# The last layer's scores of four heads in one call, and a new order of four engine programs

### What is the reference?

```python
x = _layernorm(x + _L0_gnn_ref(x, adj, L0_gnn_W, L0_gnn_a), axis=-1)          # attention, 8 heads
x = _layernorm(x + _L1_gnn_ref(x, adj, L1_gnn_W, L1_gnn_a), axis=-1)          # attention, 1 head, elu
x = _layernorm(x + _L2_gnn_ref(x, nodemask, adj, ...), axis=-1)               # relational convolution
x = _layernorm(x + _L3_gnn_ref(x, adj, Wq, Wk, Wv, Wo, bo), axis=-1)          # attention, 4 heads
...
# _L3_gnn_ref
scores = jnp.einsum('bhne,bhme->bhnm', Q, K) * scale
scores = jnp.where(mask, scores, -jnp.inf)
attn = jax.nn.softmax(scores, axis=-1)
heads = jnp.einsum('bhnm,bhme->bhne', attn, V)
concat = heads.transpose(0, 2, 1, 3).reshape(...)
return concat @ Wo.T + bo
```

### What does the change do?

`scores` makes all four heads of a tile in one call, four matmuls to four groups of rows one after another; it waits for all four exponentials of the tile before, and raises its semaphore by 2 at the end. The order of the calls in the four programs is new in all layers. Among the moves: on GpSimd `load_adj` (1 MB) stands behind the first `values` call and `load_adjtb` stands far later; on VectorE `end.terms` stands ahead of the first `l3.finish`, and `end.combine` ahead of the last two `normalize` calls; TensorE's warming calls (`awake`) are spread otherwise. The layers' semaphores are now cleared after the last wait for the stores, and the barrier behind the layers is left out unless the general path is taken.

```diff
-    def scores(self, pe, n, u):
+    def scores(self, pe, n):
 
         E, s = self.E, self.s
-        heads = (2 * u, 2 * u + 1)
-        if n == 0 and u == 0:
-            pe.wait_ge(self.l2.s["v"], 3)
+        if n == 0:
+            pe.wait_ge(self.l2.s["v"], T)
             pe.wait_ge(self.l2.s["y_out"], 3)
-        if n == 0 and u == 1:
-            pe.wait_ge(self.l2.s["v"], T)
-        need(pe, s["p"], self.H * (n - 1) + 2 * u + 2)
+        need(pe, s["p"], self.H * n)
         pe.wait_ge(s["qt"], n + 1)
         pe.wait_ge(s["kt"], n + 1)
         for g in range(NG):
             c = slice(g * N, (g + 1) * N)
-            for h in heads:
+            for h in range(self.H):
                 r = slice(h * E, (h + 1) * E)
                 ins = self.nc.tensor.matmul(self.S[h][:, c], self.kt[r, n % 2, c], self.qt[r, n % 2, c], start=True, stop=True, skip_group_check=True)
-        ins.then_inc(s["s"], 1)
+        ins.then_inc(s["s"], 2)
...
         def _(pool):
-            l0.set_parts(pool, 0); const.set_idle(pool); data.load_adj(pool); l0.set_parts(pool, 1); l0.values(pool, nc.gpsimd, 0)
...
+            const.set_idle(pool); l0.set_parts(pool, 0); l0.set_parts(pool, 1); l0.set_parts(pool, 2); l0.values(pool, nc.gpsimd, 0)
+            data.load_adj(pool); l0.high(pool, nc.gpsimd, 1); l0.low(pool, nc.gpsimd, 1); l0.values(pool, nc.gpsimd, 1)
...
+            l1.residual(pool, 3); r2.root_pool(pool, 0); r1.root_pool(pool, 3); data.load_adjtb(pool); l3.biased(pool, 0)
+            r2.root_pool(pool, 1); l3.biased(pool, 1); r2.root_pool(pool, 2); l3.mask(pool, nc.gpsimd, 0, 0)
+            l3.mask(pool, nc.gpsimd, 0, 1); r2.root_pool(pool, 3); l3.mask(pool, nc.gpsimd, 1, 0); l3.mask(pool, nc.gpsimd, 1, 1)
+            l3.mask(pool, nc.gpsimd, 2, 0); l3.biased(pool, 2); l3.biased(pool, 3); l3.mask(pool, nc.gpsimd, 2, 1)
+            l3.mask(pool, nc.gpsimd, 3, 0); l3.mask(pool, nc.gpsimd, 3, 1)
...
         def _(dve):
...
-            r3.normalize(dve, 3, 1, 2); end.terms(dve); end.combine(dve); end.decide(dve)
...
+            l3.mask(dve, nc.vector, 1, 2); l3.mask(dve, nc.vector, 1, 3); end.terms(dve); l3.finish(dve, 0, 0, 2)
...
+            end.combine(dve); r3.normalize(dve, 3, 0, 1); r3.normalize(dve, 3, 1, 2); end.decide(dve)
...
         def _(pe):
...
-            l2.transpose_x(pe, 3); l3.keys(pe, 0); l3.queries(pe, 0); l2.hidden(pe, 3); l3.transpose_x(pe, 1); l3.scores(pe, 0, 0)
-            l3.scores(pe, 0, 1); l2.gather(pe, 3); l3.queries(pe, 1); l3.keys(pe, 1); l3.vals(pe, 0); l3.scores(pe, 1, 0)
-            l3.denominators(pe, 0); l3.transpose_x(pe, 2); l3.scores(pe, 1, 1); l3.attend(pe, 0); l3.vals(pe, 1); l3.keys(pe, 2)
...
+            const.awake(pe, 0); const.product0(pe); const.awake(pe, 2); l0.hidden(pe, 0, 0); l0.hidden(pe, 0, 1); const.awake(pe, 3)
+            const.awake(pe, 1); l0.top_row(pe, 0); l0.top_column(pe, 0); const.awake(pe, 4); l0.hidden(pe, 1, 0)
...
+            l2.gather(pe, 2); l2.transpose_x(pe, 3); l3.keys(pe, 0); l2.hidden(pe, 3); l3.queries(pe, 0); l3.transpose_x(pe, 1)
+            l3.scores(pe, 0); l3.keys(pe, 1); l2.gather(pe, 3); l3.vals(pe, 0); l3.queries(pe, 1); l3.transpose_x(pe, 2)
+            l3.denominators(pe, 0); l3.attend(pe, 0); l3.scores(pe, 1); l3.keys(pe, 2); l3.vals(pe, 1); l3.queries(pe, 2)
+            l3.project(pe, 0, 0, 2); l3.scores(pe, 2); l3.denominators(pe, 1); l3.transpose_x(pe, 3); l3.attend(pe, 1)
...
-            nc.clear_and_free_semaphores(sems)
+            return sems
+
+        def closed(f, *args):
+
+            nc.clear_and_free_semaphores(phase(f, *args))
             nc.all_engine_barrier()
 
         Constants.tiles(sb, k)
-        phase(layers, pb, k, c, data, rec1, adjbad, rsum, rall, flag, stored, out_ngd)
+        sems = phase(layers, pb, k, c, data, rec1, adjbad, rsum, rall, flag, stored, out_ngd)
 
         some = nc.values_load(flag[0:1, 0:1], min_val=0, max_val=1)
         with nc.If(some > 0):
             nc.sync.wait_ge(stored, 16 * (T + 1))
+            held = nc.snapshot_sems()
+            nc.clear_and_free_semaphores(sems)
             nc.all_engine_barrier()
...
         nc.gpsimd.wait_ge(stored, 16 * (T + 1))
-        nc.clear_and_free_semaphores([stored])
+        nc.clear_and_free_semaphores(sems + [stored])
```

More of the change, by code:

```diff
@@ L1203, in _ @@
[L1203 to L1207, removed]
@@ new lines, in _ @@
+            l0.high(pool, nc.gpsimd, 2); l0.low(pool, nc.gpsimd, 2); l0.values(pool, nc.gpsimd, 2); l0.set_parts(pool, 3)
+            l0.high(pool, nc.gpsimd, 3); l0.divide(pool, nc.gpsimd, 0); l0.low(pool, nc.gpsimd, 3); l0.residual(pool, nc.gpsimd, 0)
+            l0.values(pool, nc.gpsimd, 3); l0.divide(pool, nc.gpsimd, 1); l0.residual(pool, nc.gpsimd, 1)
+            l0.divide(pool, nc.gpsimd, 2); l0.residual(pool, nc.gpsimd, 2); l0.residual(pool, nc.gpsimd, 3); l1.residual(pool, 0)
+            r1.root_pool(pool, 0); l1.residual(pool, 1); l1.residual(pool, 2); r1.root_pool(pool, 1); r1.root_pool(pool, 2)
@@ L1218, in _ @@
[L1218 to L1239, removed]
@@ L1240, in _ @@
-            l3.exps(act, 2, 1); l3.copy_k(act, 3); l3.exps(act, 2, 2); l3.exps(act, 2, 3); l3.copy_q(act, 3)
-            r3.normalize_act(act, 0); l3.copy_v(act, 2); l3.exps(act, 3, 0); l3.exps(act, 3, 1); l3.exps(act, 3, 2)
-            l3.exps(act, 3, 3); l3.reciprocals(act, 2); l3.copy_v(act, 3); r3.root_act(act, 1); l3.reciprocals(act, 3, 0, 1)
+            l0.copy_shift(act, 0); l0.factors(act, 0); l0.copy_hidden(act, 1, 0); l0.copy_hidden(act, 1, 1)
+            l0.copy_hidden(act, 2, 0); l0.bases(act, 0); l0.copy_rows(act, 0, 0); l0.copy_hidden(act, 2, 1); l0.copy_shift(act, 1)
@@ new lines, in _ @@
+            l0.factors(act, 1); l0.copy_rows(act, 0, 1); l0.copy_hidden(act, 3, 0); l0.copy_rows(act, 1, 0); l0.bases(act, 1)
+            l0.copy_shift(act, 2); l0.factors(act, 2); l0.copy_hidden(act, 3, 1); l0.copy_sums(act, 0, 0); l0.copy_rows(act, 1, 1)
+            l0.copy_shift(act, 3); l0.bases(act, 2); l0.copy_rows(act, 2, 0); l0.copy_turned(act, 0, 0); l0.copy_sums(act, 0, 1)
+            l0.copy_sums(act, 1, 0); l0.copy_rows(act, 2, 1); const.bounds(act); l0.factors(act, 3); l0.copy_turned(act, 0, 1)
@@ new lines, in _ @@
+            l0.copy_sums(act, 1, 1); l2.check(act, 0); l0.copy_turned(act, 1, 0); l0.bases(act, 3); l0.copy_rows(act, 3, 0)
+            l2.check(act, 1); l0.copy_turned(act, 1, 1); l0.copy_sums(act, 2, 0); l2.check(act, 2); l0.copy_rows(act, 3, 1)
+            l0.copy_turned(act, 2, 0); r0.root_act(act, 0); l0.copy_sums(act, 2, 1); const.lengths(act); r0.normalize_act(act, 0)
+            const.sizes(act); r0.root_act(act, 1); l1.copy_xt(act, 0); l0.copy_turned(act, 2, 1); l0.copy_sums(act, 3, 0)
@@ new lines, in _ @@
+            l2.check(act, 3); r0.normalize_act(act, 1); l1.column_exp(act, 0); l1.values_rest(act, 0); l1.copy_xt(act, 1)
+            l1.row_exp(act, 0); l0.copy_sums(act, 3, 1); r0.root_act(act, 2); r0.normalize_act(act, 2); l1.column_exp(act, 1)
+            const.raised(act); l1.values_rest(act, 1); l1.divide_rest(act, 0); l1.copy_xt(act, 2); l1.elu_exp(act, 0)
+            l1.row_exp(act, 1); r0.root_act(act, 3); nc.scalar.preload_act_table_set("exp_and_others"); l1.row_exp(act, 2)
+            l1.column_exp(act, 2); r0.normalize_act(act, 3); l1.divide_rest(act, 1); l1.values_rest(act, 2); l1.elu_exp(act, 1)
@@ new lines, in _ @@
+            l1.copy_xt(act, 3); r1.normalize_act(act, 0); l1.divide_rest(act, 2); l1.elu_exp(act, 2); l1.column_exp(act, 3)
+            l1.values_rest(act, 3); l1.row_exp(act, 3); l2.copy_xt(act, 0); r1.normalize_act(act, 1); l2.tanh(act, 0)
+            l2.copy_xt(act, 1); l1.divide_rest(act, 3); l1.elu_exp(act, 3); r1.normalize_act(act, 2); l2.tanh(act, 1)
+            l2.copy_xt(act, 2); r2.normalize_act(act, 0); l2.tanh(act, 2); r1.normalize_act(act, 3); l3.copy_xt(act, 0)
+            l2.copy_xt(act, 3); l3.copy_k(act, 0); r2.normalize_act(act, 1); l2.tanh(act, 3); l3.copy_q(act, 0)
@@ new lines, in _ @@
+            nc.scalar.preload_act_table_set("natural_log_exp_and_others"); l3.copy_xt(act, 1); l3.exps(act, 0, 0)
+            l3.exps(act, 0, 1); l3.exps(act, 0, 2); r2.normalize_act(act, 2); l3.exps(act, 0, 3); l3.copy_v(act, 0)
+            l3.copy_k(act, 1); l3.copy_q(act, 1); l3.copy_xt(act, 2); l3.reciprocals(act, 0); l3.exps(act, 1, 0); l3.exps(act, 1, 1)
+            l3.exps(act, 1, 2); l3.copy_k(act, 2); l3.copy_q(act, 2); l3.exps(act, 1, 3); r2.normalize_act(act, 3)
+            l3.copy_v(act, 1); l3.exps(act, 2, 0); l3.exps(act, 2, 1); l3.copy_xt(act, 3); l3.reciprocals(act, 1)
@@ L1243, in _ @@
+            l3.exps(act, 2, 2); l3.exps(act, 2, 3); l3.copy_k(act, 3); l3.copy_q(act, 3); r3.root_act(act, 0); l3.copy_v(act, 2)
+            l3.exps(act, 3, 0); l3.exps(act, 3, 1); l3.exps(act, 3, 2); l3.exps(act, 3, 3); l3.reciprocals(act, 2)
+            r3.normalize_act(act, 0); r3.root_act(act, 1); l3.copy_v(act, 3); l3.reciprocals(act, 3, 0, 1)
```

(90 more changed lines are left out.)

25 lines of the change are left out of this document (6 added, 19 removed).

### What does the profiler show before the change?

One profiled execution on the slowest core, in us unless ns is written; L12 is line 12 of the kernel. 1 busy time (PEld: TensorE's weight loads), 2 busy tenths in 40 slices (PEclk: granted clock), 3 DMA queues, 4 the chain that ended last, 5 costly groups with the idle time before them and its releaser, 6 DMA issues.

```text
span 127.1 us, 2968 instructions; the slowest of 8 cores (124.0 to 127.1 us)
## 1 busy us (share of the span) xinstructions
PE 102.2 (80%) x1002; PEld 72.2 (57%) x1002; DVE 90.8 (71%) x325; ACT 86.5 (68%) x203; POOL 53.9 (42%) x79
## 2 busy tenths in 40 slices
...
## 3 DMA queue, kind: packets, MB, share of 16 engines
...
## 4 chain that ended last, share of the span: by engine, by line
PE 35%; DVE 22%; issue 15%; ACT 9%; POOL 8%; DMA 7%; SPq 1%; DVEq 0%; ACTq 0%; POOLq 0%
DMA xt<-in_xt 7%; PE banks L581 4%; DVE stats L88 4%; DVE pp L557 3%; PE banks L417 3%; PE banks L546 3%; POOL pp L993 3%; DVE pp L993 2%; PE banks L683 2%; POOL xb L1060 2%; PE banks L528 2%; PE banks L746 2%; PE banks L857 2%; PE banks L207 2%; DVE moments L92 2%
## 5 line engine op out<-in xcount | busy, mean ns | idle before, releaser
L557 DVE SCALAR_TENSOR_TENSOR pp<-banks,floor,adjt 128x1024 f32<-128x1024 f32 x16 | 19.8, 1260 | 0.4 <-PE banks L546 0.4
L993 POOL TENSOR_TENSOR pp<-pp,adjtb 128x512 f32<-128x512 f32 x8 | 10.6, 1325 | 9.4 <-ACT pp L985 9.4
L128 ACT ACTIVATE rows<-rows,offset,rstd 128x128 f32<-128x128 f32 x24 | 10.5, 488 | 4.3 <-DVE offset L115 4.1
L993 DVE TENSOR_TENSOR pp<-pp,adjtb 128x512 f32<-128x512 f32 x8 | 9.4, 1204 | 4.1 <-ACT pp L985 4.1
L565 POOL TENSOR_TENSOR yv<-wh,yv 128x512 f32<-128x512 f32 x4 | 4.4, 1094 | 16.8 <-ACT yv L474 16.8
L88 DVE BATCH_NORM_STATS2 stats<-rows 128x6 f32<-128x128 f32 x48 | 10.4, 279 | 1.5 <-POOL rows L636 1.5
L423 ACT COPY wh<-banks 128x288 f32<-128x288 f32 x8 | 3.2, 399 | 12.1 <-PE banks L417 12.0
L417 PE MATMUL banks<-first,xt 128*128 128x144 f32 x32 | 8.0, 417 | 3.4 <-DMA xt<-in_xt 3.4
L985 ACT ACTIVATE pp<-banks,nobound 128x512 f32<-128x512 f32 x16 | 10.1, 688 | 0.2 <-PE banks L974 0.2
L832 PE MATMUL banks<-w2b,xt 128*128 128x256 f32 x32 | 7.8, 387 | 2.9 <-ACT xt L818 1.8
L417 PEld LDWEIGHTS banks<-first,xt 128*128 128x128 f32 x32 | 7.0, 294 | 5.0 <-DMA xt<-in_xt 3.8
...
## 6 DMA issues: line engine op xcount, KB each, us to landing
...
```

Of the source, the lines that this page charges most:

```text
L128: ins = self.nc.scalar.activation(self.rows[:, a, :], self.rows[:, a, :], ACT.Identity, bias=self.offset[:, a:a + 1], scale=self.rstd[:, a ...
L557: self.nc.vector.scalar_tensor_tensor(self.pp[:, g], self.S[g % 2][:, :].rearrange("p (h n) -> p h n", n=N), self.floor[:, n:n + 1], self. ...
L993: ops.tensor_tensor(self.pp[n % 2][:, h], self.pp[n % 2][:, h], self.data.adjtb[:, tile(n), :].rearrange("p g n -> p (g n)"), ALU.mult).th ...
```

### How long did it take before?

| | |
|---|---|
| median of three runs | 131.16 us |
| the profiled execution's own time | 131.03 us |
| its span in the trace (slowest core, core 6) | 127.1 us |
| spans of the eight cores | 124.0 to 127.1 us |
| busy, of the span: TensorE matmuls | 102.2 us (80%) |
| VectorE | 90.8 us (71%) |
| ScalarE | 86.5 us (68%) |
| GpSimd | 53.9 us (42%) |
| chain that ended last: TensorE / VectorE / ScalarE / GpSimd / DMA | 35 / 22 / 9 / 8 / 7% |

### Faster or slower?

Faster: a run takes 5.5% less time than it did.

| | before | after |
|---|---|---|
| median device time, same comparison | 131.08 us (130.48 to 132.02) | 124.44 us (123.06 to 125.94) |
| ratio, with its 95% interval | | 0.945 (0.931 to 0.958) |
| the profiled execution's own time | 131.03 us | 124.22 us |
| its span (slowest core) | 127.1 us | 120.8 us |
| spans of the eight cores | 124.0 to 127.1 us | 119.0 to 120.8 us |

What follows compares the result with a forecast made beforehand. TensorE was taken to limit most of the last layer, VectorE's verdict the end, where the stores then become the floor. 131.16 - 1.5 (scores) - 1.8 (end) - 0.5 (beginning) gave about 127.3 us, range 124.9 to 129.6.

Steps and rivals of the forecast that it cites:

- the scores: Last layer: four groups of rows side by side halve 2.08 us per tile, 1 us less each; 1.5 of 4 us counted.
- the end: Behind the last rows: terms() ahead of the last tile, barrier and clearing behind the last wait; span 125.3 instead of 127.1.
- the beginning: Start of the kernel: adj issued later leaves the first xt load, 9.24 us on the chain, more queues; perhaps 0.5 us.
- The rest of the order: New call order elsewhere in all programs: can gain or lose a few tenths; not counted in the sum.
- the feared way to a slower kernel: One call waits for four heads' banks, ending overlap, and first layers lose more: about 132.8 us; slower by over 1% 0.07.

### Why the prediction missed

The forecast was 127.3 us, 131.16 less 1.5 for the scores, 1.8 for the end and 0.5 for the beginning; it measured 124.4. Below, the first weights are VectorE's first masked weights of layer 0.

**The main cause is the 1 MB load of adj that GpSimd issued first and now issues behind its first `values` call.** Moved in the kernel before, with only GpSimd's `set_parts` calls and one check of adj that go with it, it took the time from 131.93 to 126.43 us, 5.5 of the 6.6 us. The load shared the DMA engines with the four pieces of xt that the first products need: in the first 11 us 1.05 of 2.37 MB were adj. On the profiled cores the median piece of xt landed 9.6 us after its issue, and 6.3 us after it with adj later. The Trainium skill, "DMA: Bandwidth & Descriptors", section "Issuing engines are not separate DMA queues", says that transfers started by different engines run on the same 16 DMA engines and interleave. By that rule a load on GpSimd's queue takes from SyncE's; the trace agrees, with 33.0% of the engines' time for adj beside 48.5% for all else.

**The step that failed is the beginning: that a later load of adj leaves xt more of the queues was put at "perhaps 0.5 us", and it measured 5.5.** The mechanism was named, but its size was not taken from the profile, though two readings were there. The chain began with a 9.24 us transfer of xt, and the kernel behind it is rigid: on each of the eight cores 107.7 to 107.8 us passed from the first weights to the end, so what that wait gives back arrives whole at the end. The piece was the second of four, not the first, as the prediction had it: TensorE had done the first one's products by 7.5 us and waited 3.43 us for the second. The second reading is the clock. TensorE was idle before that late piece and then was granted 0.50, that is 1.2 of 2.4 GHz, from 11 to 17 us. On the profiled core the piece's products began at 10.93 us and the first weights 8.35 us later; with adj later they began at 7.54 and the weights, at full clock, 6.14 us later. So 3.4 us come from the earlier piece and 2.2 from the work behind it, now at full clock: twelve records of the next pieces alone, which TensorE did not wait for, took 3.09 us at half the clock and 1.63 at full.

**The scores**: right in mechanism and near in size, not in place. A tile's 32 records take 1.1 us instead of 2.08, as forecast. With two calls of two heads put back, the stretch from the first weights to the end took 108.2 instead of 107.0 us, so 1.2 of the 1.5 that were counted; most of the 4 us that four tiles save on TensorE does not reach the end. The prediction had the saving on the chain for the first tile; the chain of the kernel after passes through the scores of the second to the fourth tile (89.99, 95.17 and 102.83 us) and not the first, so that the size came near is in part luck.

**The end**: 1.8 us forecast. With the verdict, the clearing and the barrier put back, the same stretch took 108.9 instead of 107.0 us, so 1.9 within the trace. But the prediction counted only the span, and put what lies outside it at nothing: with the old end 4.3 to 4.8 us of a run's time lie there, in the kernel after 2.5 to 3.4, which is 1 to 1.5 us more for the new end. The working of the 1.8 does not come out either: a last store at 122 us and 2.6 us to landing give 124.6, not 125.3 us, and 2.6 us is the median of the stores of 256 KB, while the last ones, of 128 KB, have 1.9. That it came near within the trace is in part luck; what fills the last 3.1 us behind the flag, no run shows.

**The rest of the order**: that it would "gain or lose a few tenths" elsewhere was wrong too, and it went against the total. From the first weights to the last layer's first scores the kernel after takes 68.5 us, the kernel before 65.4. So 3.0 us are lost there, in layer 0 above all (29.7 instead of 27.0 us from its first to its sixteenth weights), and they take back most of what the last layer and the end give (39.5 to 35.2 us from the first scores to the flag). With the old beginning put back into the kernel after the loss is the same (68.6 us); which of the moved calls causes it was not tried.

Put together from the first weights on: 3.0 lost, 4.2 gained up to the flag, 0.4 lost behind it, 0.8 gained in all. The kernel before with nothing but the new beginning (adj later, TensorE's and ScalarE's first calls in the new order) takes 125.45 us (ratio 0.954, 0.945 to 0.964, against 0.945, 0.931 to 0.958, of the whole change), so scores, end and all other moves together add about 1 us, if the two can be told apart at all. In the trace they add nothing on the slowest core (120.9 and 120.8 us); the 1 us goes with what the new end saves outside it. So the forecast missed by only 2.9 us because the loss in the new order hid a part of what the beginning and the end gave.

Of the feared way to a slower kernel one half did not come, exponentials, masks and TensorE no longer overlapping because one call waits for four banks: TensorE is busy 17.01 of 17.70 us from 82.3 to 100 us. The other half, a new order that loses in the first layers, did, with the 3.0 us above.
